# First attention: GpSimd sums the probabilities over key tiles, and ones are multiplied by the sums of a half

**Profiler page.** The page is one execution under the profiler, slowest core; times in us unless marked ns, Lnnn a source line. Parts: engine busy times, 40 slices in busy tenths (PEclk is TensorE's granted clock), DMA queues, the critical chain, the costliest instruction groups (busy, mean ns, idle before and its releaser), DMA issues. The chain is left out here.

```text
span 3111.7 us, 38802 instructions
## 1 busy us (share of the span) xinstructions
PE 2514.9 (81%) x14030; PEld 1242.4 (40%) x14136; DVE 1556.1 (50%) x3207; ACT 1117.4 (36%) x1996; POOL 465.2 (15%) x437
## 2 busy tenths in 40 slices
PE   5773238899999999995243699994599999979998
PEld 3553223234343434442232444543244444434544
DVE  6997145655555555532605521117577777721110
ACT  1111124144444444442120133332156666653332
POOL 3555442000000000000542200004100000000000
PEclk8985569699999999997566799996599999989999
DMA  1001228412121121101123000001301111100000
GB/s 37 1 0 43 67 67 271 145 50 73 55 68 60 60 70 54 48 23 64 35 60 87 0 0 0 0 0 51 107 20 56 41 51 47 30 13 0 0 0 27
DMA packets 140266, 146.38 MB, mean 47 GB/s; under 512 B 31617, under 2 KB 97502, under 8 KB 139352
## 3 DMA queue, kind: packets, MB, share of 16 engines
q1 hardware_dynamic: 135000, 139.64, 14.8%
q0 software_dynamic: 5120, 4.76, 0.5%
HBM read 98.70 MB, written 45.14 MB: 46 GB/s over the span
## 5 line engine op out<-in xcount | busy, mean ns | idle before, releaser
L1610 DVE TENSOR_REDUCE smaa_table<-bank 128x4 f32<-128x512 f32 x576 | 377.6, 688 | 358.3 <-PE bank L1592 275.4
L1676 ACT ACTIVATE smaa_probs<-bank 128x512 f32<-128x512 f32 x576 | 324.0, 597 | 513.5 <-PE bank L1666 367.3
L1610 DVE TENSOR_REDUCE smba_table<-bank 128x4 f32<-128x512 f32 x576 | 369.8, 688 | 113.7 <-PE bank L1592 85.6
L1676 ACT ACTIVATE smba_probs<-bank 128x512 f32<-128x512 f32 x576 | 315.9, 600 | 206.2 <-PE bank L1666 143.4
L1692 PE MATMUL bank<-smaa_probs,smaa_vs 128*64 128x512 f32 (+3 forms) x1536 | 319.1, 508 | 4.3
L1592 PE MATMUL bank<-smbo_ks,smbo_qs 84*128 84x512 bf16 (+2 forms) x896 | 242.5, 322 | 31.3 <-PEq L1326 20.7
L162 DVE SCALAR_TENSOR_TENSOR ffn_act<-bank,g_s,ffn_gate 128x512 f32<-128x512 f32 x64 | 48.0, 751 | 402.7 <-ACT ffn_gate L200 383.3
L1592 PE MATMUL bank<-smao_ks,smao_qs 72*128 72x512 bf16 (+2 forms) x896 | 240.6, 319 | 8.6 <-DVE smaa_table L1610 4.6
L1663 PE MATMUL bank<-smao_qs,smao_ks 74*128 74x512 bf16 (+3 forms) x768 | 232.7, 332 | 4.2 <-DMA smao_qs<-sma_m 2.0
L1663 PE MATMUL bank<-smbo_qs,smbo_ks 86*128 86x512 bf16 (+3 forms) x768 | 231.1, 331 | 4.6 <-ACT smba_probs L1676 2.8
L208 ACT ACTIVATE ffn_act<-bank,g_sh 128x512 f32<-128x512 f32 x128 | 87.9, 687 | 387.7 <-PE bank L263 387.7
(11 more groups left out here) (329 smaller groups left out, 3684.7 us busy)
## 6 DMA issues: line engine op xcount, KB each, us to landing
sma_v<-smap_vout SPq DMA_DIRECT2D x8, 2048.0 KB, 8.6
smaa_vs<-sma_v SPq DMA_DIRECT2D x16, 1024.0 KB, 10.3
smaa_spread<-sma_r SPq DMA_DIRECT2D x64, 256.0 KB
smao_qs<-sma_q SPq DMA_DIRECT2D x64, 144.0 KB
smao_ks<-sma_k SPq DMA_DIRECT2D x64, 144.0 KB
smbo_qs<-smb_q SPq DMA_DIRECT2D x64, 144.0 KB
smbo_ks<-smb_k SPq DMA_DIRECT2D x64, 144.0 KB
moe_outs<-moe_zeros SPq DMA_DIRECT2D x4, 1024.0 KB, 7.3
```

The costliest lines, as they stand in the source:

```text
L1610: nc.vector.tensor_reduce(out, src, AX.X, ALU.max).then_inc(m_taken, 1)
L1676: nc.scalar.activation(probs[:, g % NPB, n * 512:(n + 1) * 512], psS[(first_unit(g) + n) % NS][:, :], ACT.Exp).then_inc(p_ready, 1)
```

**Old kernel.**

| what | value |
|---|---|
| time, median of three runs | 3105.83 us |
| the profiled execution's own time | 3113.39 us |
| its span | 3111.7 us |
| TensorE busy in the span | 2514.9 us (81%) |
| VectorE, ScalarE, GpSimd busy in the span | 1556.1, 1117.4, 465.2 us |
| steps of the first attention, from 606 to 1440 us: TensorE busy | 826.77 of 834.00 us, granted clock 1.00 |
| the same stretch: VectorE, ScalarE, GpSimd busy | 422.07, 364.03, 14.64 us |

**Task.**

```python
def _L0_attn_b_ref(x, Wq, Wk, Wv, Wo):
    HEADS, D_MODEL, D_V = (16, 128, 64)
    D_K = D_MODEL // HEADS
    ...
    scores = jnp.einsum('bhqd,bhkd->bhqk', q, k) / scale
    causal = jnp.triu(jnp.ones((T, T), dtype=bool), k=1)
    scores = jnp.where(causal, jnp.asarray(-jnp.inf, scores.dtype), scores)
    attn = jax.nn.softmax(scores, axis=-1)
    ctx = jnp.einsum('bhqk,bhkd->bhqd', attn, v)
    out = ctx.transpose(0, 2, 1, 3).reshape(B, T, HEADS * D_V)
    return out @ Wo
```

**Change tried.** In the first attention the products with ones leave the steps. GpSimd adds the probabilities of the four heads over the key tiles of a half into a new buffer (total); its first add of a half reads two steps' probabilities, and step 1, whose tile 1 is narrower than tile 0, first copies 128 columns. One step after the last of a half TensorE multiplies ones by the four sums, and ScalarE copies the result. There are four buffers of probabilities instead of three, and a buffer is free once its values' products and its add are done. The sends of the maxima, GpSimd's work before, now come behind the add of the step.

```diff
@@ -1500,7 +1500,7 @@
 
     with ExitStack() as ctx:
         m = Scope(nc, ctx, tag + "a")
-        NPB = 3
+        NPB = 4 if WIDE else 3
         probs = m.sb("probs", [P, NPB, GROUP * 512])
         vs = m.sb("vs", [P, H, TPB, W])
         table = m.sb("table", [P, 2, 2, TPB, TPB])
@@ -1511,6 +1511,7 @@
         ctxT, spread = m.sb("ctxT", [P, 2, OB, 512]), m.sb("spread", [P, 2, OB, 512])
         wo = m.sb("wo", [P, NV // P, D])
         if WIDE:
+            total = m.sb("total", [P, 2, GROUP, 512])
             ones = m.sb("ones", [P, P // GROUP])
             psM, psS, psO, psD, psY = banks[0:2], banks[2:4], [banks[4:6]] * 2, banks[6], banks[7]
         else:
@@ -1539,6 +1540,7 @@
         c_ready = m.sem("c_ready")
         y_product = m.sem("y_product")
         x_ready = m.sem("x_ready")
+        summed = m.sem("summed")
         d_product, d_taken = m.sem("d_product"), m.sem("d_taken")
         VIN = 16 if WIDE else 1
         PACKS = 16 if WIDE else 16 * (GROUP + 1)
@@ -1666,12 +1668,57 @@
                     last = nc.tensor.matmul(bank[:, at:at + P], identb[:, :], lower[:, :], start=False, stop=end)
             last.then_inc(s_product, 1)
 
+
+
+        BEGINS = (1, ENDS[0] + 2)
+        ADDS = [[] for _ in range(SPG)]
+        for r in range(SPG):
+            half = STEPS[r][0]
+            first = ENDS[0] + 1 if half else 0
+            if r == first:
+                continue
+            if r == ENDS[half]:
+                ADDS[r] = [(256, 256, 0, False)]
+            elif r == ENDS[half] - 1:
+                ADDS[r] = [(128, 384, 0, r in BEGINS), (384, 128, 384, False)]
+                if r in BEGINS:
+                    ADDS[r].insert(0, (0, 128, None, True))
+            else:
+                ADDS[r] = [(0, 512, 0, r in BEGINS)]
+        ADDED = [len(adds) for adds in ADDS]
+
+        def adds_through(g):
+
+            return (g + 1) // SPG * sum(ADDED) + sum(ADDED[:(g + 1) % SPG])
+
+        def add_probs(pool, g):
+
+            t, r = divmod(g, SPG)
+            half = STEPS[r][0]
+            for n, (q0, nq, at, begins) in enumerate(ADDS[r]):
+                if n == 0:
+                    pool.wait_ge(p_ready, first_unit(g + 1))
+                    if r in BEGINS and t:
+                        pool.wait_ge(d_product, 2 * (t - 1) + half + 1)
+                count = adds_through(g - 1) + n
+                if count:
+                    pool.wait_ge(summed, count)
+                out = total[:, half, :, q0:q0 + nq]
+                before = probs[:, (g - 1) % NPB, :].rearrange("p (c q) -> p c q", q=512)[:, :, q0:q0 + nq] if begins else out
+                if at is None:
+                    pool.tensor_copy(out, before).then_inc(summed, 1)
+                else:
+                    width = 256 if r in ENDS else 512
+                    src = probs[:, g % NPB, 0:GROUP * width].rearrange("p (c q) -> p c q", q=width)[:, :, at:at + nq]
+                    pool.tensor_tensor(out, before, src, ALU.add).then_inc(summed, 1)
+
         def exps(act, g):
             for n in range(UNITS[g % SPG]):
                 if n == 0 and g >= NPB:
-                    act.wait_ge(pv_done, (g - NPB + 1) * OB)
+                    old = g - NPB
+                    act.wait_ge(pv_done, (old + 1) * OB)
                     if WIDE:
-                        act.wait_ge(d_product, g - NPB + 1)
+                        act.wait_ge(summed, adds_through(old + ((old + 1) % SPG in BEGINS)))
                 act.wait_ge(s_product, first_unit(g) + n + 1)
                 nc.scalar.activation(probs[:, g % NPB, n * 512:(n + 1) * 512], psS[(first_unit(g) + n) % NS][:, :], ACT.Exp).then_inc(p_ready, 1)
 
@@ -1694,17 +1741,12 @@
                                                     start=i == 0, stop=r == ENDS[half])
             last.then_inc(pv_done, 1)
 
-        def denominators(pe, g):
-            t, r = divmod(g, SPG)
-            half, units = STEPS[r]
-            if (r == 0 or r == ENDS[0] + 1) and 2 * t + half:
+        def denominators(pe, t, half):
+            pe.wait_ge(summed, adds_through(t * SPG + ENDS[half]))
+            if 2 * t + half:
                 pe.wait_ge(d_taken, 2 * t + half)
-            for i in sorted({piece[1] for unit in units for piece in unit}):
-                for n, unit in enumerate(units):
-                    for c, tile, q0, nq, at in unit:
-                        if tile == i:
-                            last = nc.tensor.matmul(psD[c * 32:(c + 1) * 32, q0 - half * 512:q0 - half * 512 + nq], ones[:, :],
-                                                    probs[:, g % NPB, n * 512 + at:n * 512 + at + nq], start=i == 0, stop=r == ENDS[half])
+            for c in range(GROUP):
+                last = nc.tensor.matmul(psD[c * 32:(c + 1) * 32, :], ones[:, :], total[:, half, c, :], start=True, stop=True)
             last.then_inc(d_product, 1)
 
         def take_outputs(act, g):
@@ -1719,7 +1761,7 @@
                 nc.scalar.copy(ctxT[:, half, v, :] if WIDE else stage[:, half, :], psO[half][v][:, :]).then_inc(o_taken, 1)
 
         def take_denominators(act, t, half):
-            act.wait_ge(d_product, t * SPG + ENDS[half] + 1)
+            act.wait_ge(d_product, 2 * t + half + 1)
             if t:
                 act.wait_ge(packed[half], PACKS * t)
             nc.scalar.copy(stage[:, half, :], psD[:, :]).then_inc(d_taken, 1)
@@ -1781,7 +1823,7 @@
 
 
 
-        TAKE, INVERT, SCALE, PROJECT, ADD = (0, 3, 7, 8, 9) if WIDE else (None, 4, 8, 9, 10)
+        SUM, INVERT, SCALE, PROJECT, ADD = (1, 3, 7, 8, 9) if WIDE else (None, 4, 8, 9, 10)
         TAIL = SPG + 1
 
         def due(g, after):
@@ -1863,6 +1905,8 @@
                     if not WIDE and r == 0 and t and t - 1 + NG < NT:
                         pool.wait_ge(pv_done, t * SPG)
                         place_v(pool, *divmod(t - 1 + NG, NG))
+                    if WIDE:
+                        add_probs(pool, g)
                     if m_turned(g) is not None:
                         send_maxima(pool, m_turned(g))
 
@@ -1897,8 +1941,8 @@
                         exps(act, g + 1)
                     if g < NR and g % SPG in ENDS:
                         take_outputs(act, g)
-                    if WIDE and due(g, TAKE):
-                        take_denominators(act, *due(g, TAKE))
+                    if WIDE and due(g, SUM):
+                        take_denominators(act, *due(g, SUM))
 
             @block.tensor
             def _(pe):
@@ -1927,8 +1971,8 @@
                         if WIDE and count < 2:
                             outputs(pe, g, 0)
                         outputs(pe, g, OB - 1)
-                        if WIDE:
-                            denominators(pe, g)
+                    if WIDE and due(g, SUM):
+                        denominators(pe, *due(g, SUM))
                     if due(g, PROJECT):
                         project(pe, *due(g, PROJECT))
     outer.close()
```

**Effect.** New time over old: 1.0154, so slower.

The changed kernel takes 3157.82 us in the median against 3107.72 before: a ratio of 1.0154, 95% interval 1.0136 to 1.0171. It is slower by about 50 us where 98 us less was forecast. (One of its four runs, of 8601.84 us, is left out of the ratio.) The profiled execution took 3157.04 us and its span is 3155.3 us, 43.6 us more than the span before. The last product of the context with the reciprocals starts at 1498.0 us where it started at 1454.1, 43.9 us later, so all of it is lost in the first attention.

A forecast was written before the change was run, and what follows sets the result against it. TensorE was taken as the limit of the first attention: 147 us of products with ones removed, 32 given back, 115 net, minus 12 for waits and 5 for the last tile: 98 us less, 3,008 us, range 2,983 to 3,060.

The forecast's parts named there:

- 98 us less: Whole kernel: 115 us less on TensorE's path, minus 12 us for exposed waits and 5 us for the last tile.
- TensorE is the limit, and what it stops doing shortens the stage almost one for one: First attention, 606 to 1440 us: TensorE busy 826.77 of 834 us; removing products with ones saves 147 us, 32 given back.
- GpSimd needs 29 to 38 us per tile and 4.0 to 5.2 us for a full add: GpSimd's adds, first attention: 2.0 to 2.6 ns per element, against about 45 us of TensorE per tile.
- The danger that was named: GpSimd and VectorE slow each other: adds 7.5 us or more, over 54 us per tile, kernel about 3,140 us; slower: 0.06.
- The products with ones wait one step more: End of a half, first attention: the wait was counted among what eases GpSimd falling behind; no cost of its own given.
- 12 us for exposed waits on the score banks and VectorE's reductions: First attention: 12 us allowed for waits on two score banks and VectorE's 688 ns reductions, which lose cover at step end.

**Why the prediction was wrong.**

The prediction was 3,008 us (2,983 to 3,060), faster with a chance of 0.90. The kernel took 3157.82 us, slower by 1.54%.

**The main cause.** The denominators, a transfer of 8 KB that SyncE sends to VectorE, left too late. The changed kernel multiplies ones by the sums one step after a half has ended, so SyncE sends the denominators a step later, and with them the loads for the next tile that stand behind them in its program. The write of the reciprocals of half 1 to DRAM then queues behind the loads and lands after up to 9.6 us, where 1.4 is the median; SyncE waits for it before it issues the spread, the two transfers of 256 KB that bring the reciprocals back, and the denominators of half 0 stand behind the spread. VectorE reaches their reciprocal three steps after the half, 8.4 to 9.5 us too early in each of the twelve tiles with loads, and it works in order, so the maxima behind it wait too. TensorE gets no free bank for the maxima, stands still for about 8 us, and comes back at a granted clock of 0.50: a tile takes 57.9 us. With those transfers on ScalarE's queue instead, which also frees the loads behind them, the same kernel took 3019.61 us, 138 us less, and a tile 46.6 us. The later send alone, put into the kernel before, cost 44.5 us (3154.41 against 3109.9) and made these waits 4.2 to 6.3 us; they were at most 1.1. The shorter steps alone, with the adds cut down and the denominators sent on time, made them 2.8 to 4.3 us.

**TensorE is the limit, and what it stops doing shortens the stage almost one for one.** True only while nothing else is late. Its work fell as worked out: the products with ones went from 157.0 to 32.6 us between 606 and 1440 us, 1.00 us per group as before. With the denominators on ScalarE's queue the kernel ended 90 us under the one before (3019.61 against 3109.52), and TensorE was busy 595.84 of 600 us. The forecast of 98 us less comes close for that kernel, not for this one.

**GpSimd needs 29 to 38 us per tile and 4.0 to 5.2 us for a full add.** Right: a full add took 4.5 to 4.6 us in the mean (the longest 5.3), which makes 33 us per tile, and TensorE's matmuls waited 0.7 us for a sum between 606 and 1440 us. A full step, counted as about 3.9 us, took 4.5 (ScalarE begins two in a row at 1020.01 and 1024.50), so an add about fits into a step. The danger that was named, GpSimd and VectorE slowing each other until adds take 7.5 us and the kernel 3,140 us, did not happen; the kernel is slower for another reason.

**The products with ones wait one step more.** This is the step that failed: it was counted as slack for GpSimd and put at no cost, and it cost 44.5 us in the kernel before, and 79 us in the changed kernel with most of GpSimd's adds cut away (3132.42 with the step, 3053.36 without). What hangs on the denominators was not followed: the loads behind them in SyncE's program, the round trip of the reciprocals through DRAM, and a reciprocal whose place in VectorE's order had not moved. The profile before had the sign: in ten of the tiles with loads VectorE already waited 0.18 to 1.10 us for this transfer. A chain that arrives just in time has no slack to give. In the tile compared, the transfer was issued 7.0 us later after the end of its half than before, and VectorE came to it 1.6 us earlier.

**12 us for exposed waits on the score banks and VectorE's reductions.** Mis-sized, and from another source. VectorE's reductions took 686 ns (688 before), but TensorE waited 96.8 us for them, since they had not been started. To this comes the clock: 0.89 from 700 to 1300 us against 1.00 before. With the denominators on ScalarE's queue TensorE waited 6.2 us for the maxima, so for that kernel the 12 us were enough.

**VectorE and GpSimd slowing each other** is real and small. VectorE's product of the context, two operands in SBUF, took 5.13 us where it takes 1.22 when it met an add: the add ran from 1036.49 to 1041.00 and the product ended at 1042.09, so it stood until the add was over. The Trainium skill, on the page "SBUF — State Buffer" in "SBUF: two separate sides", says that a VectorE operation with two SBUF inputs and a GpSimd operation that reads SBUF share a port pair under a lock that the first one holds for its whole instruction; this trace agrees, with 5.13 against 1.22 us. Where VectorE had time to spare it cost nothing: the same adds beside the kernel before left it at 3109.48 us against 3109.52. With all adds but the first of each half cut to 16 columns the changed kernel still took 3132.42.

The reciprocal placed two steps later, and what follows it one step later, gave 3068.35 us. TensorE then waited 60.0 us at the projection, 18.4 of it once, about as long as its one wait there in the kernel before (16.4). Not tried were the loads moved alone, or the denominators sent ahead of the spread on the same queue; how much of the 138 us is the transfer's own place and how much the loads' earlier start is not shown. The rows speak for the loads: with the loads out of the way the spread left 2.2 us after the copy of the context instead of 10.8, while the transfer arrived about as long after the spread's issue as ever (11.8 against 13.1 us).

**What to carry to other kernels.**

Before a producer is moved by a step, follow its result to the last consumer, through the program of the engine that sends it and what stands behind it there, and look for waits that are short but regular: 0.18 to 1.10 us per tile meant that there was no slack, and one step later, 5.3 us, made them 4.2 to 6.3 us. When an engine becomes faster, the transfers beside it do not (12 us before and after), and an engine that works in order turns one late transfer of 8 KB into a stall of everything behind it. A small transfer with a deadline should not stand in the issuing engine's program behind large ones that have none, nor behind a wait for something that queues after them.

**What the runs showed of the hardware.**

A transfer of 8 KB issued behind two of 256 KB on the same queue took 12 us to arrive (1021.84 to 1033.79), and one of 8 KB behind the loads up to 9.6 us, against 1.4 us in the median. On ScalarE's queue the same transfer took 7.75 us (1278.50 to 1286.25) beside a spread issued at 1274.43. The Trainium skill says on the page "DMA: Bandwidth & Descriptors", in "Issuing engines are not separate DMA queues", that transfers issued by different engines run on the same 16 DMA engines and interleave, and that issuing from several engines only saves the sequencer's time. These runs agree with the first: the transfer on the second queue still took 7.75 us beside the spread. The move to a second queue was worth 138 us here all the same: with it, SyncE's program no longer holds the denominators behind the spread, nor the loads behind its wait for the denominators.

After a wait of 8.15 us TensorE ran at a granted clock of 0.50 (1.2 GHz) from 1036 to 1039 us and at 1.00 again from 1042, so each stall cost more than its length: a tile took 11.3 us more than without the stalls (57.9 against 46.6).

A float32 add of GpSimd took 1,271 ns for 512 elements and 4,561 for 2,048, 2.1 ns per further element, and did not hold back VectorE's reductions out of PSUM, which took 686 ns in the mean, 688 before.
